# Gated attention loop: VectorE's norm work moved by a gap each, with three buffers of deviations

## What was changed

VectorE's list of phases for a step is put in another order: variance now comes one gap later (after the first pair of the next step), the addition one step and a gap later (lag 4), the last dimension after the third pair instead of the second, and the product last, after the fourth pair. The last dimension's function is cut in two; its second part (`norm_squared`) runs after the fourth pair. A batch's deviations now live longer, so `d` has three buffers instead of two, and ScalarE's copy into it waits for the addition three batches back. The statistics of the next stage's norm move from the variance of batch 6 to that of batch 7 (its other part moves with the phase of the largest lag).

```diff
-    d = c.take([P, 2, NT, H, HD])
+    D_RING = 3
+    d = c.take([P, D_RING, NT, H, HD])
...
         def deviations(b, par):
             act.wait_ge(s_on, b + 1)
-            wait(act, s_add, b - 1)
-            act.activation(d[:, par].rearrange("p t h d -> p (t h d)"), b_on[:, :], ACT.Copy).then_inc(s_dev, 1)
+            wait(act, s_add, b + 1 - D_RING)
+            act.activation(d[:, b % D_RING].rearrange("p t h d -> p (t h d)"), b_on[:, :], ACT.Copy).then_inc(s_dev, 1)
...
+            dve.tensor_reduce(d[:, b % D_RING, :, :, HD - 1], d[:, b % D_RING, :, :, 0:HD - 1], AX.X, ALU.add,
                               negate=True).then_inc(s_last, 1)
+
+        def norm_squared(b, par):
             n_ch.link(dve.tensor_scalar(scaled, norm, EPS, LN_EPS ** 0.5, ALU.add, ALU.mult))
             n_ch.link(dve.tensor_tensor(squared, scaled, scaled, ALU.mult))
             n_ch.end()
...
-            if isinstance(b, int) and b == NB - 2:
+            if isinstance(b, int) and b == NB - 1:
                 norm_ahead(c, dve, x, (s_add, AHEAD), parts=(0,))()
...
-        over_batches(dve, [(1, decayed(0)), (3, finish), (1, decayed(1)), (2, last_dimension), (1, decayed(2)), (3, add),
-                           (1, decayed(3)), (2, variance)], depth=NB,
+        over_batches(dve, [(1, decayed(0)), (3, variance), (1, decayed(1)), (4, add), (1, decayed(2)),
+                           (2, last_dimension), (1, decayed(3)), (2, norm_squared), (3, finish)], depth=NB,
                      before_last=norm_ahead(c, dve, x, (s_add, AHEAD), parts=(1,)))
```

More of the change, by code:

```diff
@@ L1960, in squares @@
             wait(act, s_ssq, b)
-            act.activation(sq[:, :, :], d[:, par].rearrange("p t h d -> p (t h) d"), ACT.Square).then_inc(s_sq, 1)
+            act.activation(sq[:, :, :], d[:, b % D_RING].rearrange("p t h d -> p (t h) d"), ACT.Square).then_inc(s_sq, 1)
         def attend(pair):
@@ L2034, in last_dimension @@
             dve.wait_ge(s_dev, b + 1)
-            total = d[:, par, :, :, HD - 1]
+            total = d[:, b % D_RING, :, :, HD - 1]
             n_ch.mark(dve.scalar_tensor_tensor(out=by_t(norm), in0=total, scalar=-1.0, in1=enT[:, :, rows], op0=ALU.mult,
@@ L2039, in last_dimension @@
             n_ch.link(dve.tensor_tensor(by_t(norm), total, by_t(norm), ALU.max))
-            dve.tensor_reduce(d[:, par, :, :, HD - 1], d[:, par, :, :, 0:HD - 1], AX.X, ALU.add,
+            dve.tensor_reduce(d[:, b % D_RING, :, :, HD - 1], d[:, b % D_RING, :, :, 0:HD - 1], AX.X, ALU.add,
                               negate=True).then_inc(s_last, 1)
+        def norm_squared(b, par):
             n_ch.link(dve.tensor_scalar(scaled, norm, EPS, LN_EPS ** 0.5, ALU.add, ALU.mult))
@@ L2057, in finish @@
             dve.wait_ge(s_rr, b + 1)
-            y = d[:, par].rearrange("p t h d -> p (t h) d")
+            y = d[:, b % D_RING].rearrange("p t h d -> p (t h) d")
             dve.tensor_tensor(y, y, rr.unsqueeze(2).broadcast_to([P, NT * H, HD]), ALU.mult).then_inc(s_y, 1)
@@ L2063, in add @@
             xb = batch_of(x, b)
-            dve.tensor_tensor(xb, xb, d[:, par].rearrange("p t h d -> p t (h d)"), ALU.add).then_inc(s_add, 1)
-        over_batches(dve, [(1, decayed(0)), (3, finish), (1, decayed(1)), (2, last_dimension), (1, decayed(2)), (3, add),
-                           (1, decayed(3)), (2, variance)], depth=NB,
+            dve.tensor_tensor(xb, xb, d[:, b % D_RING].rearrange("p t h d -> p t (h d)"), ALU.add).then_inc(s_add, 1)
+        over_batches(dve, [(1, decayed(0)), (3, variance), (1, decayed(1)), (4, add), (1, decayed(2)),
+                           (2, last_dimension), (1, decayed(3)), (2, norm_squared), (3, finish)], depth=NB,
                      before_last=norm_ahead(c, dve, x, (s_add, AHEAD), parts=(1,)))
@@ L2110, in weigh @@
             pool.wait_ge(s_y, b + 1)
-            z = d[:, par].rearrange("p t h d -> p t (h d)")
+            z = d[:, b % D_RING].rearrange("p t h d -> p t (h d)")
             pool.tensor_tensor(z, z, w.norm_w[:, :].unsqueeze(1).broadcast_to([P, NT, D]), ALU.mult).then_inc(s_z, 1)
```

## The computation

```python
    log_f_cum = jnp.cumsum(jax.nn.log_sigmoid(fg), axis=-1)
    log_D = jnp.where(ltr, log_f_cum[:, :, :, None] - log_f_cum[:, :, None, :] + ig[:, :, None, :], -jnp.inf)
    max_log_D = jnp.max(log_D, axis=-1, keepdims=True)
    D = jnp.exp(log_D - max_log_D)
    qk = jnp.einsum('bhsd,bhtd->bhst', qh, kh) / jnp.sqrt(jnp.float32(dh))
    C = qk * D
    normalizer = jnp.maximum(jnp.abs(jnp.sum(C, axis=-1, keepdims=True)), jnp.exp(-max_log_D))
    h = jnp.einsum('bhst,bhtd->bhsd', C / (normalizer + EPS_BACKEND), vh)
    mean, var = jnp.mean(h, -1, keepdims=True), jnp.var(h, -1, keepdims=True)
    h_norm = (h - mean) / jnp.sqrt(var + EPS_NORM) * norm_w
    # x = x + h_norm; then the experts' stage
```

## The kernel as it stood

| | |
|---|---|
| time, median of 3 | 794.59 us (793.88 to 796.62) |
| the profiled execution's own time | 797.22 us |
| its span, first to last instruction | 795.5 us |
| TensorE's mean granted clock | 0.906 |
| busy: PE, DVE, ACT, POOL | 646.1, 485.9, 349.7, 280.1 us |
| the attention loop in it | about 444 to 537.9 us of the span |

### Its profile

The page is one execution under the profiler, slowest core; times in us unless marked ns, Lnnn a source line. Parts: engine busy times, 40 slices in busy tenths (PEclk is TensorE's granted clock), DMA queues, the critical chain, the costliest instruction groups (busy, mean ns, idle before and its releaser), DMA issues.

```text
span 795.5 us, 16231 instructions
## 1 busy us (share of the span) xinstructions
PE 646.1 (81%) x4845; PEld 504.1 (63%) x4846; DVE 485.9 (61%) x1636; ACT 349.7 (44%) x874; POOL 280.1 (35%) x367
## 2 busy tenths in 40 slices
PE   4778996799999997997878777639279999999960
PEld 2456675467777764665655544418178999999950
DVE  3668884777777754546774467774754455555536
ACT  1333344156666665663237667625004433433420
POOL 4471212222333324221123033353013555555532
PEclk9898998699999999999999989965558999999995
DMA  8500009866666302500100000008901212112218
GB/s 270 122 1 2 0 1 108 88 83 82 82 81 82 46 4 78 188 1 14 28 14 1 2 2 1 1 1 293 372 23 50 64 61 67 57 63 66 61 38 290
DMA packets 49437, 57.43 MB, mean 72 GB/s; under 512 B 9977, under 2 KB 40126, under 8 KB 49248
## 3 DMA queue, kind: packets, MB, share of 16 engines
q1 hardware_dynamic: 43136, 44.28, 24.9%
q0 software_dynamic: 5088, 10.30, 4.4%
q10 hardware_dynamic: 1152, 2.10, 0.7%
HBM read 34.44 MB, written 10.09 MB: 56 GB/s over the span
## 4 chain that ended last, share of the span: by engine, by line
PE 48%; DVE 14%; issue 8%; POOL 4%; DMA 3%; ACT 3%; POOLq 1%; DVEq 0%; SPq 0%; ACTq 0%
PE bank L2309 10%; PE bank L2319 9%; PE bank L1846 2%; POOL work L2107 2%; DVE work L2024 2%; PE bank L1453 2%; PE bank L2287 2%; PE bank L353 2%; PE bank L2264 2%; PE bank L1004 2%; PE bank L972 2%; PE bank L1077 1%; PE bank L1463 1%; DMA work<-work 1%; PE bank L1056 1%
## 5 line engine op out<-in xcount | busy, mean ns | idle before, releaser
L2366 ACT ACTIVATE work<-bank,early 128x128 f32<-128x128 f32 x180 | 51.5, 369 | 95.1 <-PE bank L2309 95.0
L2309 PE MATMUL bank<-early 128*128 128x128 f32 x720 | 89.7, 279 | 0.0
L2309 PEld LDWEIGHTS bank<-early 128*128 128x128 f32 x720 | 86.0, 196 | 0.1
L2319 PE MATMUL bank<-work 128*128 x360 | 85.1, 380 | 0.3 <-ACT work L2366 0.3
L2536 POOL DMA_INDIRECT results<-work x45 | 50.5, 1123 | 63.7 <-DVE work L2494 63.7
L1166 ACT ACTIVATE work<-bank 128x384 f32<-128x384 f32 x128 | 59.6, 490 | 26.7 <-PE bank L1061 26.0
L2319 PEld LDWEIGHTS bank<-work 128*128 128x128 f32 x360 | 65.0, 190 | 7.6 <-issue 0.5
L2527 POOL DMA_INDIRECT early<-normalised,work x45 | 44.8, 996 | 59.8 <-DVE work L2475 40.0
L1264 DVE CUSTOM_DVE_ANT_0 work<-bank,causal 128x128 f32<-128x128 f32 x128 | 36.5, 285 | 33.1 <-PE bank L1045 31.5
L1944 ACT ACTIVATE work<-bank,work 128x256 f32<-128x256 f32 (+1 forms) x128 | 43.4, 422 | 27.0 <-PE bank L1838 27.0
L1266 DVE CUSTOM_DVE_ANT_0 work<-bank,causal 128x256 f32<-128x256 f32 x128 | 53.7, 420 | 0.2 <-issue 0.2
(11 more groups left out here) (326 smaller groups left out, 1603.7 us busy)
## 6 DMA issues: line engine op xcount, KB each, us to landing
work<-work SPq DMA_DIRECT2D x96, 128.0 KB, 4.8
work<-in_L_ffn_w SPq DMA_DIRECT2D x2, 3584.0 KB, 30.6
work<-in_L_ffn_w SPq DMA_DIRECT2D x1, 5120.0 KB, 17.3
work<-results SPq DMA_DIRECT2D x8, 512.0 KB, 7.4
early<-in_ctx_T SPq DMA_DIRECT2D x2, 1024.0 KB, 11.3
work<-in_L_ffn_w SPq DMA_DIRECT2D x1, 2048.0 KB, 11.9
normalised<-early ACTq DMA_DIRECT2D x8, 256.0 KB, 6.2
out<-x SPq DMA_DIRECT2D x8, 256.0 KB, 3.7
```

What stands on the lines that cost most here:

```text
L2309: ins = pe.matmul(b_h[par][:, f * P:(f + 1) * P], b_.w1s[:, par, n, f * P:(f + 1) * P], b_.xsT[:, par, n, :], start=(n == 0), stop=(n == N ...
L2319: ins = pe.matmul(b_o[par][:, 0:D], b_.hT[:, par, f, :], w2[:, bass.ds(e, 1), f, :].rearrange("p a d -> p (a d)"), start=(f == 0), stop=(f ...
L2366: ins = act.activation(b_.hT[:, par, f, :], banks[2 + par][:, f * P:(f + 1) * P], ACT.Gelu, bias=b_.b1T[:, bass.ds(e, 1), f])
```

## Timing with the edit

Faster: a run takes 1.2% less time than it did.

The kernel after took 784.88 us (median of 4, 782.81 to 789.12), the kernel before in the same comparison 795.52 us: a ratio of 0.9875 (95% interval 0.9826 to 0.9924), so 1.25% faster. The profiled execution took 782.81 us with a span of 781.0 us.

The account below looks back on a forecast made before the run. VectorE's wait for GpSimd's power was taken to bound full-clock loop steps. Four such steps gave 5.6 us, two slow-clock steps 1.6, the tail cost 2.2: 5.0 us less, 789.6 us, range 786.5 to 793.0.

Parts of the forecast that it names:

- up to 1.1 us of work between two pairs is free: Loop, VectorE's gaps between pairs: waiting about 1.1 us for TensorE, it can do norm work up to 1.1 us free.
- the tail would give something back: After the loop: last power waits for the next norm's statistics, putting about 2.2 us on the path.
- the wait for the power was the limit in the steps at full clock: Loop: VectorE stands 1.75 us for GpSimd's power; moving it ahead makes 10.0 us steps 8.6 us.
- Its fear that ScalarE's squares: Loop: squares delay the next decays, step near 10 us, tail pays 3 us, about 797.5 us; slower had 0.05.
- the price of the first three steps with norm work: Early loop: two steps at a clock near 0.84 gain an estimated 0.8 us each, 1.6 us.
- that has everything but product and addition: Loop: the one step without those two operations takes 8.3 us, against 10.0 us for full steps.
- The later steps (full clock): Loop: four steps at full clock go from 10.0 to 8.6 us, 1.4 us less each, 5.6 us in all.
- each gap as about 1.13 us: Loop, VectorE: four gaps of about 1.13 us plus four pairs of 1.02 us make a step of 8.6 us.

## Afterwards

### Why the gain was twice the forecast

**Main cause of the measured outcome.** The kernel got 10.6 us faster (795.52 to 784.88 us) because VectorE's four pairs of heads in a step (scores times decays, two instructions a pair) now come 2.07 us apart in every step. That is the distance at which TensorE and VectorE hand the scores back and forth in the loop's first step too, where there is no norm work. From the loop's first pair to its last it took 78.15 us before and 64.15 us after. Two waits had held it, not one: VectorE stood up to 1.75 us a step for GpSimd's power, and, between the second pair and the last dimension (the phase `last_dimension`), 1.04 us for ScalarE's copy of the deviations. The second showed in only three steps (3.1 us in all), the first without a wait for the power and two at a lowered clock, in which TensorE was late for ScalarE too; in the later steps the first wait had pushed the second pair back, so the deviations were already there. Removing either wait alone uncovers or lengthens the other. With only the wait for the power taken away the kernel took 795.4 us, a ratio to the kernel before of 0.9985 (0.9946 to 1.0023), and the wait for the deviations showed in all seven steps with norm work, 7.3 us. With only the last dimension moved it took 801.0 us (1.0066, 1.0037 to 1.0094), and the wait for the power grew from 9.6 to 12.4 us. Both times the tail, from the last pair to the next stage, was longer as well, by 3.8 and 5.2 us; the loop itself got 2.8 and 2.2 us shorter. Only both together gave 14.0 us in the loop.

**What held of the prediction.** It said that up to 1.1 us of work between two pairs is free, and that the tail would give something back because the next norm's statistics now stand ahead of the last power. Both are in the trace after: the gaps hold 0.68 to 1.1 us of work and the pairs stay 2.07 us apart. It also said that the wait for the power was the limit in the steps at full clock. That is half of it: with that wait alone taken away such a step still took 9.3 us, 10.04 before and 8.27 after. Its fear that ScalarE's squares, behind a later last dimension, would set the step near 10 us did not come true: in the trace after they start 0.1 us behind the last dimension (472.59 us) and the step stays at 8.27 us.

**The step that failed: the price of the first three steps with norm work.** The prediction took the stretch from 453.2 to 461.5 us, 8.3 us, as a step "that has everything but product and addition". It was cut 1.6 us short, ahead of the step's variance: from the step's first pair at 452.91 to the next step's at 462.81 us it is 9.90 us. So a step that already lost 1.6 us was taken for an undisturbed one. Its main cause, the 1.04 us wait for the deviations and a last dimension of 1.4 us behind it, had no price there, and none in the later steps, where it was hidden. The next two steps took 11.64 and 10.27 us; the prediction named the deviations and TensorE for them and gave 0.8 us for each. These three steps took 31.81 us before and 24.87 us after, 1.6, 3.4 and 2.0 us less: 6.9 us in all, where the sum had 1.6.

**The other terms.** The later steps (full clock) gave 7.1 us for the 5.6 forecast: they went to 8.27 us, not 8.6. The prediction took each gap as about 1.13 us, the addition's 0.68 and 0.45 us idle, on top of the pair's 1.02 us; but the addition starts 0.94 us behind the pair's start, so the two rows overlap by 0.08 us and the distance is 2.07 us. The tail cost 3.5 us for the 2.2 forecast: 2.9 us until the last power starts (3.5 us behind the last variance, which itself was done 0.6 us earlier), and 0.7 us behind it. Letting GpSimd take the next norm's two powers after its last one, and nothing else, brought the tail from 18.7 to 15.4 us. So the sum was 6.9 + 7.1 - 3.5 = 10.5 us, beside 5.0 forecast; the tail's error hid part of the two others.

**The clock.** Before, TensorE's granted clock fell in the loop after steps in which TensorE had waited up to 1.45 us at a time for VectorE: to 0.57 over 462.81 to 466.09 us and to 0.50 over 472.70 to 474.45 us, which is the 1.2 GHz level, and rose again.

```profile
462.81:466.09 3.28, 3.28 (x32) 1.77 (x31) 1.65 (x3) 1.95 (x5) 2.62 (x1) 0.57 0.00 0
472.70:474.45 1.75, 1.73 (x13) 1.33 (x14) 0.74 (x2) 0.49 (x2) 0.90 (x1) 0.50 0.00 0
```

In both kernels with one of the two waits left, pairs at a low clock took mostly 0.6 to 0.7 us more each. In the three kernels without either wait it stayed at 1.00, 2.4 GHz, through the loop. But a wait is not enough for a fall: in the later steps of the kernel before, TensorE waited 1.69 us once a step and the clock stayed at 1.00. No run set the clock by itself, so how much of the 6.9 us of the early steps is the clock's is not settled. An estimate: the later steps of the same kernel, at full clock and with the same order of work, took 10.04 us, and the second and third step with norm work 1.6 and 0.2 us more than that, so about 2 us would be the clock's and the rest the waits'. Two pairs of the kernel before came late (2.28 and 2.80 us) though VectorE had waited for nothing but TensorE; these 0.9 us are the part that is plainly the slow TensorE's.

**The tail's 0.7 us.** While GpSimd multiplies by the weights, VectorE's normalisation of the next stage, which now stands between the last product and the last addition, took 2.15 us for four tiles instead of 1.38 us (one of the four took 1.18 us, the others 0.40). The Trainium skill, "SBUF — State Buffer", section "SBUF: two separate sides", says that a VectorE instruction in a 2-port mode takes turns with any GpSimd instruction on one pair of ports, and one with two SBUF inputs with a GpSimd instruction that reads SBUF, each for its whole length. For GpSimd's product the traces agree: a 128x16 operation of VectorE that takes 0.17 us otherwise took 0.57 us at 508.29 us and ended at 508.86, as GpSimd's product ended (507.74 + 1.09 = 508.83). The scores times decays, which read PSUM, kept their 1.02 us beside the same product (from 482.88 us, the product from 482.93 us). For GpSimd's power they do not: it took 2.90 us from 484.78 us, and VectorE's addition, which has two SBUF inputs and began inside it at 485.88 us, kept its 0.68 us.

```profile
484.78 2.90 POOL L2110 TENSOR_TENSOR work<-work,minus_half 128x16 f32<-128x16 f32 x1 [0.76 <-DVE work L2054]
485.88 0.68 DVE L2067 TENSOR_TENSOR x<-x,work 128x512 f32<-128x512 f32 x1
...
507.74 1.09 POOL L2115 TENSOR_TENSOR work<-work,early 128x512 f32<-128x512 f32 x1 [3.48 <-DVE work L2062]
508.29 0.57 DVE L2054 SCALAR_TENSOR_TENSOR work<-work 128x16 f32<-128x16 f32 x1
```

**The third buffer** was not what brought the gain: with two buffers the kernel took 785.35 us, a ratio to before of 0.9875, the same as with three; ScalarE's copy waits 0.17 us for the addition and had 0.2 us to spare. (The list of phases moves the addition by three gaps, from behind the third pair to behind the second pair of the next step, not by a step and a gap.)

### What to carry to other kernels

List all waits of the in-order engine inside one period, in the early iterations too, where the pipeline is not yet full: a wait that shows there and is gone later can be hidden behind another, and comes back when that one is removed. Cut a period from an instruction to the same instruction of the next, and compare with the first period that has none of the side work; here that was the floor. When two such waits stand in one ring of engines, try both moves together before either is thrown away: here each alone measured as no gain or a loss (2.8 and 2.2 us in the loop, less than the tail took back), and both together 1.25% (14.0 us in the loop). The tail is a piece of work of its own: look there for what the new order puts ahead of the last link of the chain.

### What the runs showed of the hardware that was not expected

The granted clock of TensorE fell with it busy 4.03 of 5.60 us just before, with only the wait for the power taken away, where its longest wait for VectorE was 1.03 us. It fell elsewhere behind waits of 1.45 us (the kernel before) and 1.99 us (the last dimension moved alone), and did not fall behind waits of 1.69 us in the later steps of the former and of the same 1.99 us in the later steps of the latter; the length of a single wait doesn't tell. The same kind of scores (two matmuls, 32x256) took 0.80 us where it fell and 0.48 us at full clock. The stretch ahead of the loop, about 440 us of the same code, varied by 4.6 us between the six profiled executions, two fifths of what the change brings; only stretches between two named instructions could carry the comparison of traces.
